# Query and key stages of a four-layer kernel: the next input's transpose is put ahead of the queries', and both key copies are scaled in one instruction

**Profile.** The page is one execution under the profiler, slowest core; times in us unless marked ns, Lnnn a source line. Parts: engine busy times, 40 slices in busy tenths (PEclk is TensorE's granted clock), DMA queues, the critical chain, the costliest instruction groups (busy, mean ns, idle before and its releaser), DMA issues. The chain is left out here.

```text
span 3007.0 us, 55507 instructions
## 1 busy us (share of the span) xinstructions
PE 2486.6 (83%) x16024; PEld 2025.3 (67%) x16024; DVE 1575.9 (52%) x4371; ACT 1325.8 (44%) x3147; POOL 972.3 (32%) x1298
## 2 busy tenths in 40 slices
PE   5799999988797853985789999998599998773895
PEld 3477777767686752973467777777477786772784
DVE  3366666644214345226767666654588885526111
ACT  2365666753222431323456666674344442242231
POOL 0143444321204555534333233322333330545002
PEclk9999999999797975997989999999799998995997
DMA  8122222211574363511022222210200001254684
GB/s 272 32 74 77 70 85 74 72 40 59 206 269 116 109 204 116 175 62 52 21 87 71 64 87 71 84 43 16 81 1 1 0 0 53 73 162 164 238 307 157
DMA packets 150859, 296.58 MB, mean 99 GB/s; under 512 B 25158, under 2 KB 110407, under 8 KB 144561
## 3 DMA queue, kind: packets, MB, share of 16 engines
q1 hardware_dynamic: 138416, 262.92, 26.0%
q0 software_dynamic: 12288, 31.83, 3.5%
HBM read 240.25 MB, written 64.56 MB: 101 GB/s over the span
## 5 line engine op out<-in xcount | busy, mean ns | idle before, releaser
L799 DVE CUSTOM_DVE_ANT_0 prob_l<-ps_l,bias_l,nsn 128x1024 f32<-128x1024 f32 (+3 forms) x256 | 276.7, 1081 | 107.6 <-DVEq L798 60.6
L799 DVE CUSTOM_DVE_ANT_0 cur_sb<-ps_h,bias_s,nsn 128x128 f32<-128x128 f32 (+3 forms) x256 | 139.7, 546 | 237.7 <-DVEq L798 237.4
L727 PE MATMUL ps_l<-khi,stage 128*128 128x512 f32 (+3 forms) x512 | 257.8, 503 | 0.0
L874 ACT ACTIVATE prob_l<-prob_l,nmax 128x1024 f32<-128x1024 f32 (+3 forms) x256 | 252.1, 985 | 2.2 <-DVE nmax L799 1.7
L733 PE MATMUL ps_pt<-ident_sb,prob_l 128*128 128x128 f32 x1664 | 236.4, 277 | 6.0 <-ACT cur_sb L858 2.1
L858 ACT ACTIVATE cur_sb<-ps_pt 128x128 f32<-128x128 f32 (+3 forms) x256 | 110.7, 433 | 264.3 <-PE ps_pt L733 264.3
L692 POOL TENSOR_TENSOR stage<-qo,stage 64x256 fp32r<-64x256 f32 x256 | 199.7, 780 | 47.8 <-POOLq L691 47.8
L733 PEld LDWEIGHTS ps_pt<-ident_sb,prob_l 128*128 128x128 f32 x1664 | 185.9, 141 | 36.5 <-ACT cur_sb L858 15.4
L284 PE MATMUL ps_q<-wf,xnT 128*128 128x512 f32 (+1 forms) x384 | 149.9, 544 | 63.4 <-ACT xnT L321 52.0
L683 POOL COPY nsn<-nsn 128x4 f32 (+1 forms) x128 | 26.2, 204 | 527.0 <-DVE diff L816 378.6
L2273 POOL TENSOR_TENSOR ss<-simx,sim 128x4096 f32<-128x4096 f32 x16 | 113.4, 7085 | 238.2 <-DVE simx L2422 238.2
(11 more groups left out here) (338 smaller groups left out, 6166.9 us busy)
## 6 DMA issues: line engine op xcount, KB each, us to landing
mlp_ws<-in_L_ffn_experts_dram SPq DMA_DIRECT2D x39, 2052.0 KB, 7.5
xs<-slot_rows SPq DMA_DIRECT2D x156, 128.0 KB, 2.1
slot_outputs<-ys SPq DMA_DIRECT2D x156, 128.0 KB, 1.9
slot_rows<-zero_sb SPq DMA_DIRECT2D x1, 16384.0 KB, 52.3
bias_l<-in_fside_16xSxS_dram SPq DMA_DIRECT2D x16, 512.0 KB, 3.4
mlp_w<-in_L_ffn_experts_dram SPq DMA_DIRECT2D x8, 1024.0 KB, 7.9
bias_by_partition<-bias_table SPq DMA_DIRECT2D x16, 512.0 KB, 4.1
bias_l<-bias_by_partition SPq DMA_DIRECT2D x16, 512.0 KB, 3.3
```

Of the source, the lines that this page charges most:

```text
L727: ins = pe.matmul(out, stage[:, b, s, x.h % 2, x.h // 2, :], att[part][:, b * S + lo:b * S + hi], start=False, stop=part == "klo", skip_gr ...
L799: dve.tensor_tensor_reduce(out=spans(x, prob), in0=scored(x), in1=spans(x, bias), scale=-1.0, scalar=nsn[:, b, s, h:h + 1], op0=ALU.add, o ...
L874: act.activation(prob[x.s][:, x.h, 0:x.W], prob[x.s][:, x.h, 0:x.W], ACT.Exp, bias=nmax[:, x.b, x.s, x.h:x.h + 1], scale=-1.0, accum_out=r ...
```

**Starting point.**

- time, median of 3 runs: 3006.38 us (3005.73 to 3015.39)
- the profiled execution: 3008.76 us
- its span from first to last instruction: 3007.0 us
- busy in the span: PE, DVE, ACT, POOL: 83%, 52%, 44%, 32%
- first stage, start of the products of tile 2, of tile 15: 36.69, 123.97 us
- second stage, start of tile 1's copy of b2, end of the last key split: 1383.98, 1512.97 us

**Task.**

```python
xn = ln(x, g_norm)                       # rows of 256
q = (xn @ Wq).reshape(b, n, 16, 64)      # 1024 columns
kv = xn @ Wkv                            # 64 key and 64 value columns
k, v = kv[..., :64], kv[..., 64:]
q = l2norm(q) * q_scale                  # l2norm(t) = t / max(|t|, 1e-12), each head by itself
k = l2norm(k) * k_scale
sim = einsum('bhid,bjd->bhij', q, k) * 8.0 + attn_bias
...
```

**Modification.** There are four edits, all in `qkv_phase`:

- PE: in each iteration `transpose_x` (of tile X - 1) stands directly behind `products` (of tile X - 2), with `transpose_qk` (of tile X - 4) last.
- ACT: `results` is cut in two. The copies of b0 and b1 stay in their place, then comes `transposed_x`, then `later_results` (the copy of `v`, and the squares in the second stage), and `transposed_q` last.
- DVE: both halves of `kk` are written by one instruction whose inputs are repeated by a stride of zero, in either stage.
- POOL, second stage: the queries' multiplication `qn` waits for the null score `nsn` of its tile (step "null") in place of the inverse norms `rn` (step "rn"). `nsn` is DVE's instruction behind the keys.

```diff
-        dve_k = ph.steps("nulln k kdup null")
+        dve_k = ph.steps("nulln k null")
...
-                pe.wait_ge(dve_k.sem, dve_k.after("kdup", t))
+                pe.wait_ge(dve_k.sem, dve_k.after("k", t))
...
-            pipeline(pe, NT, 4, (2, products), (4, transpose_qk), (1, transpose_x))
+            pipeline(pe, NT, 4, (2, products), (1, transpose_x), (4, transpose_qk))
...
                     act.activation(raw[:, u, BANK:2 * BANK], ps_q[:, BANK:2 * BANK], ACT.Copy).then_inc(act_r.sem, 1)
+
+            def later_results(t, u):
                 act.wait_ge(dve_r.sem, dve_r.after("b2", t))
                 act.activation(att["v"][:, bass.ds(t, 1), :], raw[:, u, V:V + DH].unsqueeze(1), ACT.Copy).then_inc(act_r.sem, 1)
                 if normal:
...
-            stages = [(0, root), (2, results), (4, transposed_q), (1, transposed_x)]
+            stages = [(0, root), (2, results), (1, transposed_x), (2, later_results), (4, transposed_q)]
...
-                for i in range(2):
-                    k_t = raw[:, u, INNER:QK]
-                    if normal:
-                        dve.scalar_tensor_tensor(kk[:, u % 2, i, :], k_t, rn[:, u % 2, H:HN], ktab[:, 0, :], ALU.mult,
-                                                 ALU.mult).then_inc(dve_k.sem, 1)
-                    else:
-                        dve.tensor_tensor(kk[:, u % 2, i, :], k_t, ktab[:, 0, :], ALU.mult).then_inc(dve_k.sem, 1)
+                twice = [P, 2, DH]
+                k_t, by = (v.unsqueeze(1).to_broadcast(twice) for v in (raw[:, u, INNER:QK], ktab[:, 0, :]))
+                if normal:
+                    dve.scalar_tensor_tensor(kk[:, u % 2], k_t, rn[:, u % 2, H:HN], by, ALU.mult, ALU.mult).then_inc(dve_k.sem, 1)
+                else:
+                    dve.tensor_tensor(kk[:, u % 2], k_t, by, ALU.mult).then_inc(dve_k.sem, 1)
...
-                    gp.wait_ge(dve_n.sem, dve_n.after("rn", t))
+                    gp.wait_ge(dve_k.sem, dve_k.after("null", t))
```

**Outcome.** Run time went down by 1.6%.

| | before | changed |
|---|---|---|
| time, median | 3010.89 us (3005.73 to 3016.27, 4 runs) | 2961.65 us (2961.01 to 2963.72, 4 runs) |
| the profiled execution, its span | 3008.76, 3007.0 | 2961.01, 2959.3 |
| first stage, start of the products of tile 2, of tile 15 | 36.69, 123.97 | 36.95, 103.69 |
| second stage, copies of b2 of tiles 1, 13, 15 | 1383.98, 1486.87, 1501.28 | 1364.55, 1444.44, 1455.79 |
| its last key split ends | 1512.97 | 1465.31 |

The ratio is 0.9837, with a 95% interval from 0.9814 to 0.9861: faster by 1.6%. The prediction said 2960. The kernel before has one run more here than in the table ahead of the prediction, 3016.27 us, which moves its median from 3006.38 to 3010.89.

A forecast was written before the change was run, and what follows sets the result against it. Each stage was taken as a ring of waits, with no engine busy throughout. Gains of 18.7, 0.5, 21.8 and 6.0 us sum to 47.0, taking 3008.76 to 2961.8, or 2959.4 in median terms, called 2960; range 2948 to 2972.

The forecast's parts named there:

- first stage, 13 steps: First stage, tile 2 to tile 15: a tile falls from 6.71 to 5.27 us, times 13, 18.7 us gained.
- first stage, tiles 0 to 2: First stage's opening steps, no qo yet: xnT only passes v, 0.26 each, 0.5 us gained.
- second stage, 12 rounds: Second stage: a round falls from 8.57 to 6.75 us, times 12, 21.8 us gained.
- its start: Second stage's start: tile 1's xnT no longer stands behind v and squares, 1.2 us gained.
- tiles 13 to 15: Second stage, copy of b2 of tile 13 to that of tile 15: 5.75 us a tile, 2.9 us gained.
- the drain: Second stage, copy of b2 of tile 15 to the last split: 1.9 us gained, between 1.3 and 3.6.
- The ends: Second stage outside its 12 rounds: gains of 1.2, 2.9 and 1.9 us, together 6.0 us.
- A: Rival: PE's clock stays low in part of the second stage, costing 6 to 8 us, about 2967; chance 0.15.
- B: Rival, second stage: the combine isn't held, gain grows by 10 to 15 us, 2945 to 2950; chance 0.08.
- C: Rival: khi and klo held too, or PE waits 0.3 us a first-stage tile, 2964 to 2967; chance 0.10.
- D: Rival, either stage: PE waits for another eviction instead, half the gain (about 2983) or none (about 3006); chance 0.05.
- E: Rival, second stage: slower through rows POOL fetches, issued behind the later qn, 3006 and above; chance 0.02.

The follow-up runs named there:

- e5: The changed kernel with ACT's order of before put back (qo copied ahead of xnT): median 3012.35 us, ratio 0.9996 to the kernel before.
- e6: The changed kernel with PE's order of before put back (input transposes last): median 2975.73 us, ratio 0.9885 to the kernel before.
- e7: The changed kernel with DVE's second-stage order altered, xn and the sums ahead of the combines: median 2961.08 us, ratio 0.9828 to the kernel before.
- e8: The changed kernel with DVE's sums first, then xn and the combines, and ACT's root behind the squares: 2947.22 us, ratio 0.9778 to the kernel before.
- e4: The changed kernel with the keys written by two instructions again, qn still behind nsn: median 2968.0 us, ratio 0.9853 to the kernel before.
- e9: The changed kernel with only ACT's root put behind the squares: median 2964.35 us, ratio 0.9833 to the kernel before.
- r0_changed_again: The changed kernel itself, unaltered, run again on another chip: median 2965.59 us, ratio 0.9833 to the kernel before.
- e1: The changed kernel with two key instructions and qn behind rn again, keeping PE's and ACT's new orders: 2972.26 us, ratio 0.9869 to the kernel before.
- e2: The kernel before with only the single key instruction and the later qn, PE's and ACT's orders as before: 3007.69 us, ratio 0.9979.

**Why the prediction was right.**

The mechanism was right in both stages, and most terms came out a little too small. That 2961.65 lies only 1.65 from the forecast is in part luck, as shown below. By the terms of the prediction, in us:

| term | predicted | measured | from |
|---|---|---|---|
| first stage, 13 steps | 18.7 | 20.5 | 87.28 - (103.69 - 36.95) |
| first stage, tiles 0 to 2 | 0.5 | 0.1 | 12.47 - 12.41 |
| second stage, 12 rounds | 21.8 | 23.0 | 102.89 - 79.89 |
| its start | 1.2 | 1.4 | 6.24 - 4.87 |
| tiles 13 to 15 | 2.9 | 3.1 | 14.41 - 11.35 |
| the drain | 1.9 | 2.2 | 11.69 - 9.52 |
| sum | 47.0 | 50.3 | |
| difference of the spans | 47.0 | 47.7 | 3007.0 - 2959.3 |

*First stage.* The mechanism was right: xnT had stood behind qo, and is now through before PE asks. The term was 0.14 a tile too small. The first products without a gap ahead of them show a length of 4.09 and not 4.19, and from their start to the input's transposes are 3.92 us and not 4.02. PE's own work is then 5.13 and not 5.22, and I had added 0.05 to be careful. e5 and e6 show that this gain needs ACT's order: it brings 0.72 of a step alone, and PE's order 0.89 more once ACT's is there.

*Second stage.* The key instruction took 0.345 (0.34 predicted), the combine 1.70 (1.68), the clock was 1.00 in all 12 rounds. The round was 6.66 and not 6.75. In the earlier trace rows DVE still had a pause of 0.23 before b2, which the sum kept; now that row has no idle time, but the next one waits 0.16 for ACT's roots, so the pause mostly moved. From the start of the sums to that row it was 1.73 before and is 1.65 now, and this is the 0.09:

```profile
1423.96 1.28 DVE L419 TENSOR_REDUCE n<-sq 128x17 f32<-128x1088 f32 x1
1425.69 0.17 DVE L423 TENSOR_SCALAR nf<-nr 128x17 f32<-128x17 f32 x1
```

```profile
1403.25 1.28 DVE L421 TENSOR_REDUCE n<-sq 128x17 f32<-128x1088 f32 x1
1404.90 0.18 DVE L425 TENSOR_SCALAR nf<-nr 128x17 f32<-128x17 f32 x1
```

That the combine would be held was a bound from one near row, the keys', and it could have been wrong: the reason given, two tiles from SBUF, is not the whole condition, as xn in e7 shows. Its price was 1.21 a round; e8, where nothing of length is held, is 1.26 shorter, though there PE and no longer DVE is the bound.

*The ends.* All three came within 0.3. Tiles 0 to 2 of the first stage seem to have gained nothing, but two things cancel. The step from tile 1 to tile 2 fell from 5.44 to 4.97, and that from tile 0 to tile 1 by 0.48 if the length of tile 0's products is taken out. That makes 0.95, nearly twice the 0.5 predicted: xnT had waited not only for the copy of v, but with it for DVE's copy of b2 (ACT stood idle for 2.16 us ahead of v in both tiles, until that copy was made). Against it tile 0's own products took 6.75, before 5.86. In the thirteen traces this length lies between 5.67 and 7.25, and a second trace of the changed kernel has 5.73, so it is scatter of the stage's start. That PE ran part of it at its lower clock is argued from these lengths alone: the profile's clock column reads 1.00 there.

*Between the stages* 2.3 us went back, which no term of mine covers: from the start of the last key split of the first stage to the first copy of b2 in the second are 1243.5 in the trace of before and 1245.8 in that of the changed kernel. Over all traces of this study this stretch, whose code is the same, lies between 1242.4 and 1248.9, in no relation to the edits: the second trace of the changed kernel itself has 1248.9. I take it for scatter. Another 0.3 went where the first products began, 24.54 against 24.22. So the agreement to 1.65 us is better than the terms deserve: they were 3.3 short, and the scatter took 2.3 of that. A second stroke of luck lies in the medians. The 2960 took off 2.4, since the profiled execution lay above the median of the three runs before. With the fourth run it lies 2.1 below that median, and the medians differ by 49.2 where the prediction has 3006.4 - 2960 = 46.4.

*The rivals.* A (clock) is out by the window's 1.00 and by the products behind tile 0, none of them longer than 4.19. B (the combine not held) is out by its line, 1698 ns at the median. C is out: khi and klo take 0.29 inside qn, and PE has no gap in the first stage. D is out: behind tile 0, PE's products in the second stage wait for xnT, 1.7 at most. Three of the rows name the copy of v instead (0.57, 1.22 and 1.45), but nothing in PE's list waits for it; it ends just before the products start, and xnT 0.15 earlier. E is out: the held combine has no wait for a DMA in its row.

**What to carry to other kernels.**

In a ring of engines, ask of each engine's list what the next engine needs soonest, and put that first: a copy that feeds the next tile had stood behind one that nobody waited for, and in the first stage reordering PE's list without ACT's made it worse. When a VectorE instruction is as long as the GpSimd one beside it, look for what will stand there when it is moved away: moving the GpSimd instruction's start moved the hold from 1.94 on the keys to 1.70 on the combine, and it ended only in the kernel that puts a reduction there. Effects in different engines may be sized from one round's timeline, but read them from the stage's rows: the long stretch between the two stages, which no edit touches, varied by 6.5 us from trace to trace.

**What the runs showed of the hardware that was not expected.**

- A tensor_scalar of 128x256 float32 from SBUF to SBUF, with one tile as input, was held beside GpSimd's tensor_tensor (1.38 against 0.41, e7), while a tensor_reduce of 128x1088 (1.28, e8), a cast from PSUM and a subtraction with one input from PSUM (0.29 each) were not.
- The hold works both ways: GpSimd's multiplication took 2.19 in the place of 1.90 when the combine had started 0.05 before it. The traces of e4, e9 and r0_changed_again repeat this (2.19 to 2.20).
- Repeating inputs by a stride of zero costs nothing to be seen: 128 columns took 0.345, where the estimate from 64 columns at 0.271 and 256 at 0.47 was 0.34. No run has 128 columns without the repeat.
- With PE idle for 1.53 to 1.68 us in each tile of the second stage the clock was 1.00 (e1). Over the 12 rounds it was 0.91 in e2 and in e5 and 0.88 in the kernel before, where the gaps ahead of the products were 1.9 to 2.8. What decides between these isn't shown.
